# An edge filter moved from a gather pass into a sorting loop, with longer records and deeper buffers, on one Trainium2 core

## Chip, cores and metric

The kernel runs on one core of a Trainium2 (trn2) chip. The metric is the device time of one execution in microseconds. TensorE's clock has two levels, 1.2 and 2.4 GHz; the profile gives the granted one as a share of 2.4 GHz.

## What is computed

Four graph layers run one after the other on 3125 nodes with 48 features and 100000 edges, each followed by a residual and a normalisation. Only the first layer and the records that it shares with the others are touched here:

```python
gate = jax.nn.silu(edge_attr @ F1W + F1b) @ F2W + F2b          # 100000 x 48, edge_attr is 100000 x 40
gate = gate + (ei * (ej @ adapt)).sum(-1, keepdims=True)
cw = jnp.where(distances < CUT, 0.5 * (jnp.cos(jnp.pi * distances / CUT) + 1.0), 0.0)
mj = node_mult[dst]
msg = gate * h[dst] * (cw * mj)[:, None]
agg = jax.ops.segment_sum(msg, src, num_segments=N)
...
for i in range(L):                                             # 4 attention layers
    score = (qi * kj).sum(-1) + 0.1 * (edge_attr * qi[:, :RBF]).sum(-1) + logm[dst]
    es = jnp.exp(jnp.minimum(score - smax[src], 20.0))
    ...
```

The other three layers are two propagations over the weighted adjacency (5 and 10 rounds) and a relation layer that gathers one row an edge.

## The kernel before

**Sorting.** `sort_edges` (L74) counts the edges of each pair of 128-node blocks, fills the record table `REC` with empty records, and then runs the ranking loop: 100 steps of 1000 edges (125 partitions by 8). A step loads the edge attributes into `rec` (SP, L355), adds six numbers an edge from `meta` (VectorE, L430: cut-off CW, weight W, NORM, source lane SL, destination lane DL, row index GIDX), finds each edge's place (TensorE L392, L395 and L401; VectorE L434 to L448) and scatters the 56-number records (224 bytes) into `REC` with eight indirect DMAs on GpSimd (L372). A slot of `rec` is free when its scatters have landed; there are four.

**Groups.** From then on edges stand in 1488 tiles of 128, in 372 groups of four (G). A group's records are one DMA of 128 runs of 896 bytes. `adjacency` (L557) builds the weighted blocks, and writes for each group the one-hot matrices `OHT` (384 KB), which the gate pass and the attention passes read again. Its records come by DMAs that GpSimd issues (L592).

**Gate pass.** `gate_pass` (L1048) runs over the 372 groups with four buffers. SP loads a group's records (L1092) and one-hots (L1096); the one-hots' buffer is free when the adds of four groups before are done (`s_agg`). TensorE, in the order written out in `in_turns`: `places` reads four block numbers into registers and works out the addresses, `turn_attributes` transposes the edge attributes (L1141), `make_gates` of the group before (L1167), `gathers` reads table rows by one-hot products (L1024, three bf16 parts of each table), `filters` (L1159), `add` of three groups before sums the messages by source (L1178). ScalarE copies the attributes, applies Silu (L1117) and keeps sums; VectorE does the rest, the split of the messages into three bf16 parts included (L1193 to L1239).

**Attention.** `attention_pass` (L1334) runs four times over the same groups, with 12 buffers (`laps`), four sets of gather results (KEPT) and the stages lagged by turns. A turn of TensorE is `addresses(n)`, `add(n-5)`, `gathers(n)`, `turn_scores(n-1)` (L1417, L1418, behind a wait for the maximum before), `gather_tops(n-2)` (L1426). A turn of VectorE is keys(n) L1494, products(n) L1499, differences(n-2) L1514, totals(n) L1503, capped(n-2) L1519, top(n-1) L1507. ScalarE makes the messages (L1456), GpSimd splits them (L1474, L1481).

Propagation (`p_row`, read in 512-byte runs from the adjacency) and the relation pass (`l_rec` by SP at L1916, row gathers by GpSimd at L1929) follow; the latter reads the records too.

Of the kernel before, what the change touches and what calls it, by code (L numbers as in the profile page):

```python
# [22 lines left out]
P = 128  # L23
# [20 lines left out]
RW = 56  # L44
META = RW - CW
# [28 lines left out]
def sort_edges(nc, mem, io):  # L74
# [6 lines left out]
    RSLOTS = 4  # L81
    FR = 12
    with ExitStack() as ctx:
# [245 lines left out]
        place = sb("place", [EP, RSLOTS, RT], I32)  # L329
        s_zero = sem("s_zero")  # L330
# [9 lines left out]
        s_dve2 = sem("s_dve2")  # L340
        turned = [ps(f"turned{b}", [NB, RT, P], BF16) for b in range(2)]
        keys = [ps(f"keys{b}", [EP, 2, 512]) for b in range(2)]
        start = [ps(f"start{b}", [EP, RT, NB]) for b in range(2)]
        ea = io["edge_attr_40"].rearrange("(p t) f -> p t f", p=EP)

        with nc.Block() as block:
            @block.sync
            def _(sp):
                sp.wait_ge(s_zero, 1)
# [13 lines left out]
            def _(pool):  # L363
                nc.gpsimd.memset(rec[:], 0.0).then_inc(s_zero, 1)
                with pool.Fori(0, RSTEPS // RSLOTS) as i:
# [12 lines left out]
            @block.scalar  # L378
            def _(act):
                with act.Fori(0, RSTEPS // 2) as i:  # L380
                    for b in range(2):
                        act.wait_ge(s_turned, 2 * i + b + 1)
                        nc.scalar.copy(ohbT[:, b, :, 0:EP], turned[b][:, :, 0:EP]).then_inc(s_evac, 1)

            @block.tensor
            def _(pe):
                with pe.Fori(0, RSTEPS // 2) as i:
                    for b in range(2):

                        pe.wait_ge(s_hot, 4 * i + 2 * b + 2)  # L390
                        for j in range(RT):
                            nc.tensor.transpose(turned[b][:, j, 0:EP], ohb[:, b, j],  # L392
                                                mem["ident_bf"][0:EP, 0:EP])
                        for j in range(RT):
                            last = nc.tensor.matmul(keys[b][:, j // 4, (j % 4) * EP:(j % 4 + 1) * EP],  # L395
                                                    keyp[:, b, j:j + 1].to_broadcast([EP, EP]),
                                                    mem["ident_hf"][0:EP, 0:EP], start=True, stop=True)
                        last.then_inc(s_turned, 1)
                        pe.wait_ge(s_evac, 2 * i + b + 1)
                        for j in range(RT):  # L400
                            last = nc.tensor.matmul(start[b][:, j], ohbT[:, b, j, 0:EP],  # L401
                                                    run[:, :, bass.ds((2 * i + b) * RT + j, 1)],
                                                    start=True, stop=True)
                        last.then_inc(s_rank, 1)

            @block.vector
            def _(dve):
# [14 lines left out]
                def ranks(n, slot, first):  # L422

                    STEPS = 17
# [5 lines left out]
                    v.tensor_copy(rec[:, slot, :, CW:RW], meta[:, cols]).then_inc(s_meta, 1)  # L430

                    dve.wait_ge(s_rank, n + 1)
                    for j in range(RT):
                        ch.note(v.scalar_tensor_tensor(  # L434
                            same[:, j], keys[b][:, j // 4, (j % 4) * EP:(j % 4 + 1) * EP],
                            keyf[:, bass.ds(n * RT + j, 1)], mem["lower"][0:EP, 0:EP],
                            ALU.is_equal, ALU.mult, accum_out=inside[:, j:j + 1]))
                    ch.step(v.tensor_tensor(part[:], start[b][:], ohc[:, b], ALU.mult))
# [13 lines left out]
                in_turns(dve, [(hots, 0), (ranks, 1)], RSLOTS, RSTEPS)  # L452


def constants(nc, mem):

    with nc.sbuf_tensor("diff", [P, P], F32) as diff, nc.semaphore("s_diff") as s_diff, \
# [11 lines left out]
        def _(dve):  # L469
# [6 lines left out]
            dve.wait_ge(s_made, 6)  # L476
# [80 lines left out]
def adjacency(nc, mem):  # L557
# [3 lines left out]
    with ExitStack() as ctx:  # L561
        room = Room(nc, ctx, "a_")
        rec = room.sb("rec", [P, SLOTS, G * RW])
# [22 lines left out]
        with nc.Block() as block:  # L586
            @block.gpsimd
            def _(pool):
                def load(n, b, first):
                    if not first:  # L590
                        pool.wait_ge(s_hot, n - 3)
                    pool.dma_start(rec[:, b], mem["REC_G"][bass.ds(n, 1)].rearrange("g p w -> p (g w)")  # L592
                                   ).then_inc(s_rec[b], 16)
# [54 lines left out]
            def _(dve):  # L648
                v = nc.vector

                def column(b, at):
                    return rec[:, b].rearrange("p (j w) -> p j w", w=RW)[:, :, at:at + 1].to_broadcast([P, G, P])
# [40 lines left out]
def scratch(nc):  # L693
# [10 lines left out]
    for name, shape, dt in (("ident_bf", [P, P], BF16), ("ident_hf", [P, P], F16), ("ident", [P, P], F32),  # L704
                            ("apart", [P, P], BF16), ("upper", [P, P], F32), ("lower", [P, P], F32),
                            ("iota", [P, P], F32)):
# [287 lines left out]
def places(nc, pe, mem, n):  # L994
# [5 lines left out]
    both = values[0]  # L1000
    first = pe.snap(both >> 11)
    s = pe.snap(both - first * FIRST).with_bounds(min_val=0, max_val=(NB - 1) * SW3)
    at = [v.with_bounds(min_val=0, max_val=(NB - 1) * DW) for v in (first, *values[1:])] + [s]
    if not isinstance(n, int):
        for j in range(G):
# [4 lines left out]
    return at  # L1010
# [37 lines left out]
def gate_pass(nc, mem, io):  # L1048

    SLOTS = 4  # L1050
    with ExitStack() as ctx:
        room = Room(nc, ctx, "g_")
        rec = room.sb("rec", [P, SLOTS, G * RW])
        hot = room.sb("hot", [P, SLOTS, G, HOT, P], BF16)
        eaT = room.sb("eaT", [RBF, 2, G * P])
        act_t = room.sb("act_t", [H + 1, 2, G * P])
        msg3 = room.sb("msg3", [P, 2, 3, G, SW], BF16)
        rest = room.sb("rest", [P, G, SW])
# [993 lines left out]
```

## Time and profile before

| | us |
|---|---|
| runs (3) | 16189.14, 16189.44, 16192.79; median 16189.44 |
| profiled execution | 16190.25 |
| its span | 16188.6 |
| TensorE busy in the span | 10350.3 |
| VectorE busy | 7016.7 |
| GpSimd busy | 4152.9 |
| ScalarE busy | 3399.0 |

PE is TensorE's products, PEld its weight loads, DVE VectorE, ACT ScalarE, POOL GpSimd, SP SyncE, which issues most DMAs. An `x` number is a count. An idle time before an instruction stands with what ended it, behind an arrow; "issue" means that the profile shows nothing that it waited for. Busy times of pipelined products are modelled. Averages over the span mix stages with different limits, so each stage is read by itself.

### The profile page before, as it was taken

What the parts mean: (1) busy time and instruction counts of PE and PEld (TensorE: products, weight loads), DVE (VectorE), ACT (ScalarE), POOL (GpSimd) and SP (SyncE); (2) the same over time, 40 slices, a digit from 0 to 9 for tenths busy, and PEclk for the clock granted to TensorE, in tenths of its full rate; (3) what the DMA queues carried; (4) which work ended last, traced back from release to release, by engine and by line L of the source; (5) the groups of instructions that cost most, each with busy time, mean ns of one, the idle gap of its engine ahead of it and who ended that gap; (6) DMA issues with size and microseconds to landing.
All of it is one profiled execution on the core that took longest, in us unless ns stands there. A gap on an engine that the chain in (4) does not pass through costs nothing. (4 is left out here: it accounts for less than half of the span.)

```text
span 16188.6 us, 351073 instructions
## 1 busy us (share of the span) xinstructions
PE 10350.3 (64%) x112144; PEld 7364.0 (45%) x112145; DVE 7016.7 (43%) x20376; ACT 3399.0 (21%) x11659; POOL 4152.9 (26%) x5679
## 2 busy tenths in 40 slices
PE   3443666566666666657577577577698999833332
PEld 2443555444444444457567477477222333433322
DVE  6445888622222222277777677677300000122211
ACT  2001333211111111135345245255000000100000
POOL 2775111100000000024234144144000000177765
PEclk9999777655555555589899799799799999655555
DMA  3112777511111111146456366266699999322278
GB/s 123 33 33 79 244 244 243 171 51 50 51 50 51 50 51 50 50 136 211 122 181 211 98 204 210 92 211 198 162 268 248 290 290 289 94 41 42 42 33 30
DMA packets 2389293, 2157.30 MB, mean 133 GB/s; under 512 B 283482, under 2 KB 2071050, under 8 KB 2389147
## 3 DMA queue, kind: packets, MB, share of 16 engines
q1 hardware_dynamic: 2177338, 1857.20, 40.6%
q0 software_dynamic: 104672, 103.09, 7.0%
q10 hardware_dynamic: 107136, 195.08, 3.3%
q8 instruction: 89, 1.46, 0.0%
q14 instruction: 58, 0.47, 0.0%
HBM read 1742.01 MB, written 411.89 MB: 133 GB/s over the span
## 5 line engine op out<-in xcount | busy, mean ns | idle before, releaser
L1474 POOL TENSOR_TENSOR s_rest<-s_msg 128x196 f32<-128x196 f32 x1488 | 762.2, 512 | 6549.4 <-ACT s_msg L1456 6549.4
L1929 POOL DMA_INDIRECT l_row<-H,l_rec x1488 | 1448.1, 973 | 3369.5 <-DMA l_rec<-REC 2794.1
L1714 PE MATMUL p_acc<-p_row,p_feats 128*48 128x512 f32 (+1 forms) x5600 | 2194.1, 554 | 26.7 <-ACT p_feats L1742 14.0
L1038 PE MATMUL l_sums<-l_msg,l_oh 128*128 128x49 f32 x2976 | 721.0, 417 | 1350.3 <-DVEq L1965 1350.3
L1024 PE MATMUL s_gotd<-m_table_d,s_hot 128*128 x17856 | 1423.7, 206 | 215.3 <-DMA s_hot<-OHT 192.6
L1714 PEld LDWEIGHTS p_acc<-p_row,p_feats 128*48 128x48 f32 x5600 | 682.7, 124 | 1536.8 <-issue 1519.7
L1456 ACT ACTIVATE s_msg<-s_gotd,s_es 128x49 f32<-128x49 f32 x5952 | 1304.3, 303 | 48.7 <-ACT s_es L1449 0.3
L1024 PE MATMUL s_small<-m_table_s,s_hot 128*128 x17856 | 1304.6, 185 | 0.9
L1038 PEld LDWEIGHTS l_sums<-l_msg,l_oh 128*128 128x128 f32 x2976 | 662.6, 328 | 1410.1 <-issue 1410.1
L1207 DVE TENSOR_TENSOR g_gated<-g_gate,g_shift 128x192 f32<-128x192 f32 x372 | 133.1, 358 | 2677.7 <-PE g_gate L1167 2677.7
L1141 PE MATMUL g_eat<-m_ident,g_rec 128*40 128x128 f32 x1488 | 377.2, 409 | 1252.6 <-DMA g_hot<-OHT 1252.6
L1438 PE MATMUL s_sums<-s_msg,s_hot 128*128 128x49 bf16 x5952 | 620.1, 186 | 834.1 <-issue 668.3
L1024 PEld LDWEIGHTS s_gotd<-m_table_d,s_hot 128*128 128x128 bf16 x17856 | 1020.9, 96 | 241.2 <-issue 225.8
L372 POOL DMA_INDIRECT REC<-rec,place x800 | 949.9, 1187 | 256.3 <-issue 242.8
L1507 DVE TENSOR_REDUCE s_tops<-s_mt 128x512 f32 (+1 forms) x1488 | 1013.5, 681 | 0.0
L1024 PEld LDWEIGHTS s_small<-m_table_s,s_hot 128*128 128x128 bf16 x17856 | 1003.1, 97 | 16.4 <-issue 1.3
L1438 PEld LDWEIGHTS s_sums<-s_msg,s_hot 128*128 128x128 bf16 x5952 | 492.0, 96 | 923.3 <-issue 857.7
L1494 DVE SCALAR_TENSOR_TENSOR s_key<-s_rec,s_gotd 128x196 f32<-128x196 f32 x1488 | 533.4, 358 | 847.0 <-PE s_small L1024 847.0
L1417 PE MATMUL s_mt<-s_hot,m_apart 128*128 128x128 bf16 x5952 | 825.1, 219 | 4.7 <-DVE s_tops L1507 4.7
L1418 PE MATMUL s_mt<-m_ident_bf,s_raw 128*128 128x128 bf16 x5952 | 826.8, 220 | 0.0
L682 DVE SCALAR_TENSOR_TENSOR a_acc<-a_acc,m_keep,a_sums 128x256 f32<-128x256 f32 x1488 | 710.8, 478 | 231.3 <-DMA ADJ<-a_acc 174.4
L1963 DVE TENSOR_TENSOR l_msg<-l_row,l_rec 128x192 f32<-128x192 f32 x372 | 136.0, 365 | 1555.9 <-DMA l_row<-H,l_rec 1555.9
(372 smaller groups left out, 22031.5 us busy)
## 6 DMA issues: line engine op xcount, KB each, us to landing
p_row<-ADJ SPq DMA_DIRECT2D x400, 1600.0 KB
s_hot<-OHT SPq DMA_DIRECT2D x1488, 384.0 KB, 3.0
s_rec<-REC SPq DMA_DIRECT2D x1488, 112.0 KB, 2.8
OHT<-a_turned ACTq DMA_DIRECT2D x372, 384.0 KB, 2.6
ADJ<-a_acc SPq DMA_DIRECT2D x1116, 128.0 KB, 1.9
g_hot<-OHT SPq DMA_DIRECT2D x372, 384.0 KB
ADJ<-a_acc ACTq DMA_DIRECT2D x372, 128.0 KB, 1.8
REC<-fill SPq DMA_DIRECT2D x124, 336.0 KB, 3.7
```

Source lines behind the costliest of these rows:

```text
L372: nc.gpsimd.indirect_dma_start(out=mem["REC"], out_offset=bass.IndirectOffsetOnAxis(ap=place[:, b, j:j + 1], axis=0), in_=rec[:, b, j], in ...
L682: v.scalar_tensor_tensor(acc[:, slot], acc[:, (slot - 1) % (SLOTS * G)], mem["keep"][:, bass.ds(n * G + j, 1)], sums[b % 2][:, j], ALU.mul ...
L1024: last = nc.tensor.matmul(out, hot, table[k][:, bass.ds(at, w)], start=(k == 0), stop=(k == 2))
L1038: return nc.tensor.matmul(flat[:, bass.ds(at, SW)], hot, msg, start=False, stop=False, skip_group_check=True)
L1417: nc.tensor.matmul(mt[:, j], mem["apart"][:], hot[:, b, j, 1], start=True, stop=False)
L1418: last = nc.tensor.matmul(mt[:, j], upper(raw[:, b % KEPT, j:j + 1]).to_broadcast([P, P]), mem["ident_bf"][:], start=False, stop=True)
L1438: last = nc.tensor.matmul(sums[:, 0:SW], hot[:, b, j, 2], thirds[k], start=(j == 0 and k == 0), stop=(j == G - 1 and k == 2))
L1456: last = nc.scalar.activation(msg[:, b % KEPT, j], gotd[b % KEPT][:, j, SW:2 * SW], ACT.Copy, scale=es[:, b % 2, j:j + 1])
L1474: nc.gpsimd.tensor_tensor(rest[:, b % KEPT].rearrange("p g w -> p (g w)"), msg[:, b % KEPT].rearrange("p g w -> p (g w)"), upper(msg[:, b ...
L1507: v.tensor_reduce(tops[:, bass.ds(n, 1)], mt[:].rearrange("p j e -> p (j e)"), X, ALU.max).then_inc(s_top, 1)
L1714: last = nc.tensor.matmul(acc[0:H, q, 0:n * P], feats[:, u], block_row[:, u, cols], start=first and u == 0, stop=False, skip_group_check=True)
L1929: nc.gpsimd.indirect_dma_start(out=row[:, b, j], out_offset=None, in_=table, in_offset=bass.IndirectOffsetOnAxis(ap=rec[:, b, j * RW + GID ...
```

## The change

1. The edge filter (two products, Silu) and its product with the cut-off move into the ranking loop, which reads the attributes a second time, transposed by the host (`edge_attr_T`). The 48 gate values are kept in the record, which grows to 104 numbers (416 bytes). `keys` and `start` have one buffer instead of two there.
2. Each pass reads only the numbers that it needs (`numbers`): 512 short runs a group in place of 128 long ones, of 24 bytes in the adjacency, 216 in the gate pass, 196 in attention, 16 in the relation pass.
3. The gate pass has 12 buffers, four gather buffers, the order of `laps`, the split into thirds on GpSimd, and no filter.
4. In attention the stages behind the gathers come a turn later, the block numbers are read ahead of the adds, the address work is cut in two, and the cap is a tensor-tensor operation against a constant tile.

```diff
-RW = 56
-META = RW - CW
+GATES = 56
+RW = GATES + H
+META = GATES - CW
...
+                        sp.dma_start(eaT[:, b].rearrange("f (t p) -> f t p", p=EP),
+                                     io["edge_attr_T"][:, bass.ds((RSLOTS * i + b) * RT, RT)]).then_inc(s_eat[b], 16)
...
                         pool.wait_ge(s_place, RSLOTS * i + b + 1)
+                        pool.wait_ge(s_gated, RSLOTS * i + b + 1)
...
+                def silu(n, slot, first):
+                    half = RT * EP // 2
+                    for k in range(2):
+                        act.wait_ge(s_z, n * 2 + (k + 1))
+                        nc.scalar.activation(hidden[0:H, slot % 2, k * half:(k + 1) * half], zp[k][:], ACT.Silu,
+                                             bias=f1b[:, 0:1]).then_inc(s_silu, 1)
...
+                in_turns(act, [(evacuate, 0), (silu, 0)], RSLOTS, RSTEPS)
...
+                    if past(n, 1):
+                        pe.wait_ge(s_dve2, n * STEPS - (STEPS - READ))
...
+                    for k in range(2):
+                        nc.tensor.matmul(zp[k][:], f1w[:], eaT[:, slot, k * half:(k + 1) * half], start=True, stop=True
+                                         ).then_inc(s_z, 1)
...
+                    pe.wait_ge(s_silu, n * 2 + 2)
+                    if past(n, 1):
+                        pe.wait_ge(s_gated, n)
+                    for j in range(RT):
+                        last = nc.tensor.matmul(gate[:, j], hidden[:, slot % 2, j * EP:(j + 1) * EP], f2w[:],
+                                                start=True, stop=True)
+                    last.then_inc(s_gate, 1)
...
+                in_turns(pe, [(lists, 0), (filters, 0), (starts, 0), (gates, 0)], RSLOTS, RSTEPS)
...
+                    v.tensor_tensor(rec[:, slot, :, GATES:RW], gate[:],
+                                    meta[:, bass.ds(n * RT, RT), 0:1].to_broadcast([EP, RT, H]), ALU.mult
+                                    ).then_inc(s_gated, 1)
-                in_turns(dve, [(hots, 0), (ranks, 1)], RSLOTS, RSTEPS)
+                in_turns(dve, [(hots, 0), (ranks, 1), (weigh, 1)], RSLOTS, RSTEPS)
...
+def numbers(mem, n, a, b):
+    return mem["REC_G"][bass.ds(n, 1)].rearrange("g p (j w) -> p (g j) w", w=RW)[:, :, a:b]
...
-    SLOTS = 4
+    SLOTS = 12
+    KEPT = 4
...
+                    sp.dma_start(rec[:, b], numbers(mem, n, CW, RW)).then_inc(s_in[b], 16)
...
+                    act.wait_ge(s_got, n + 1)
+                    if past(n, KEPT):
+                        act.wait_ge(s_split, n - (KEPT - 1))
+                        act.wait_ge(s_agg, n - (KEPT - 1))
+                    nc.scalar.copy(msg[:, b % KEPT, :, H], got[b % KEPT][:, :, 80])
+                    nc.scalar.copy(ejm[:, b % KEPT], got[b % KEPT][:, :, H:81]).then_inc(s_ej, 1)
...
-                in_turns(pe, [(read_places, 0), (turn_attributes, 0), (make_gates, 1), (gathers, 0), (filters, 0),
-                              (add, 3)], SLOTS)
+                laps(pe, [(offsets, 0), (add, 4), (addresses, 0), (gathers, 0)], SLOTS)
...
+                laps(pool, [(less_high, 0), (less_middle, 0)], SLOTS)
...
+                laps(dve, [(crossed, 0), (shifted, 1), (shifts, 0), (times_h, 1), (cut_off, 0)], SLOTS)
...
-                laps(pe, [(addresses, 0), (add, 5), (gathers, 0), (turn_scores, 1), (gather_tops, 2)], SLOTS)
+                laps(pe, [(offsets, 0), (add, 6), (first_addresses, 0), (gather_tops, 3), (turn_scores, 2),
+                          (other_addresses, 0), (gathers, 0)], SLOTS)
...
-                laps(act, [(keep_sums, 5), (exponent, 2), (messages, 2)], SLOTS)
+                laps(act, [(keep_sums, 6), (exponent, 3), (messages, 3)], SLOTS)
...
-                    v.tensor_scalar(diff[:, b % 2], diff[:, b % 2], CAP, None, ALU.min).then_inc(s_diff, 1)
-                laps(dve, [(keys, 0), (products, 0), (differences, 2), (totals, 0), (capped, 2), (top, 1)], SLOTS)
+                    v.tensor_tensor(diff[:, b % 2], diff[:, b % 2], mem["cap"][:], ALU.min).then_inc(s_diff, 1)
+                laps(dve, [(keys, 1), (differences, 3), (products, 1), (capped, 3), (totals, 1), (top, 2)],
+                     SLOTS)
...
+                    sp.dma_start(rec[:, b], numbers(mem, n, NORM, GATES)).then_inc(s_in[b], 16)
```

## Rows read from the trace of the kernel before

**Rows 1.** Busy time by stage: stretch, length, engines (instructions), clock, DMA share, GB/s.
```profile
0.00:254.00 254.00, 59.58 (x880) 33.66 (x881) 174.39 (x162) 89.33 (x43) 3.05 (x13) 1.00 0.47 176
254.00:1462.00 1208.00, 560.28 (x3200) 510.77 (x3200) 507.02 (x2900) 98.90 (x100) 951.47 (x801) 1.00 0.20 33
1519.00:3100.00 1581.00, 1057.47 (x7440) 866.10 (x7440) 1318.44 (x2605) 606.14 (x744) 199.63 (x372) 0.76 0.71 243
3172.00:6880.00 3708.00, 2467.69 (x18600) 1577.88 (x18600) 995.93 (x4093) 527.95 (x1116) 0.00 (x0) 0.50 0.16 51
7017.00:7937.00 920.00, 703.23 (x17732) 670.71 (x17732) 695.33 (x2218) 454.11 (x2207) 376.55 (x736) 0.99 0.66 206
```
**Rows 2.** Timeline, gate pass: start, length, engine, line, idle before.
```profile
6800.22 0.39 PE L1024 MATMUL g_got<-m_table_d,g_hot 128*128 x3
...
6801.49 1.94 PE L1159 MATMUL g_zp<-g_eaT,g_f1w 40*48 40x512 f32 x2
...
6803.36 0.68 PE L1178 MATMUL g_sums<-g_msg,g_hot 128*128 128x49 bf16 x12
...
6804.20 0.33 SPq L1096 DMA_DIRECT2D g_hot<-OHT  x1
...
6807.34 1.01 PE L1141 MATMUL g_eat<-m_ident,g_rec 128*40 128x128 f32 x4 [3.30 <-DMA g_hot<-OHT]
...
6808.28 1.94 PE L1167 MATMUL g_gate<-g_f2w,g_act_t 49*128 49x48 f32 x8
```
**Rows 3.** Waits of SP's queue, whole span: total us, times, longest.
```profile
SPq L1096 <- PE g_sums L1178: 3265.2, 368, 14.0
```
**Rows 4.** Busy time in the steady part of an attention pass.
```profile
7200.00:7800.00 600.00, 451.90 (x11914) 436.10 (x11912) 468.47 (x1492) 305.37 (x1488) 254.80 (x498) 1.00 0.68 210
```
**Rows 5.** Timeline of two turns of attention.
```profile
7500.23 0.68 DVE L1507 TENSOR_REDUCE s_tops<-s_mt 128x512 f32 x1
...
7502.44 0.18 PE L1438 MATMUL s_sums<-s_msg,s_hot 128*128 128x49 bf16 x1 [0.57 <-issue]
...
7503.77 0.36 DVE L1494 SCALAR_TENSOR_TENSOR s_key<-s_rec,s_gotd 128x196 f32<-128x196 f32 x1 [0.50 <-PE s_small L1024]
...
7504.94 0.68 DVE L1507 TENSOR_REDUCE s_tops<-s_mt 128x512 f32 x1
```
**Rows 6.** TensorE's sequencer, 7500 to 7505: ns least/median/most, first and last start.
```profile
L1415 PEldq EVENT_SEMAPHORE  x2: 51/51/51, 7501.0 to 7503.3; - x2
...
L996 PEldq TENSOR_LOAD <-m_where x2: 330/330/331, 7501.3 to 7504.0; - x2
```
**Rows 7.** Timeline, ranking loop: first two steps, and one scatter later.
```profile
263.11 1.01 PE L392 MATMUL turned<-m_ident_bf,ohb 125*25 125x125 bf16 x8
...
266.34 3.54 PE L401 MATMUL start<-run,ohbT 25*125 x16 [1.17 <-ACT ohbT L383]
...
269.81 1.02 PE L392 MATMUL turned<-m_ident_bf,ohb 125*25 125x125 bf16 x8
...
1420.30 1.19 POOL L372 DMA_INDIRECT REC<-rec,place  x1 [0.31 <-issue]
```
**Rows 8.** Groups by line: busy us, mean ns, idle before.
```profile
L1474 POOL TENSOR_TENSOR s_rest<-s_msg 128x196 f32<-128x196 f32 x1488 | 762.2, 512 | 6549.4 <-ACT s_msg L1456 6549.4
...
L1207 DVE TENSOR_TENSOR g_gated<-g_gate,g_shift 128x192 f32<-128x192 f32 x372 | 133.1, 358 | 2677.7 <-PE g_gate L1167 2677.7
```
**Rows 9.** DMA rate: fill, start of an attention pass, propagation in 25 us slices.
```profile
20.00:120.00 100.00, 25.43 (x760) 22.09 (x760) 66.29 (x100) 80.02 (x38) 0.00 (x0) 1.00 0.97 366
...
7020.00:7032.00 12.00, 9.50 (x128) 8.38 (x128) 5.39 (x17) 1.08 (x5) 1.03 (x2) 0.74 1.03 369
...
GB/s 290 290 290 290 282 182 290 290 290 290 290 162 290 290 290 285 0 31 290 290 290 290 290 290 290 290 290 290 290 290 290 290 290 290 290 290 290 290 290 290
```
**Rows 10.** Busy time in the relation nodes.
```profile
13900.00:14000.00 100.00, 99.65 (x275) 55.30 (x274) 6.15 (x12) 22.81 (x37) 0.00 (x0) 0.50 0.00 0
```
**Rows 11.** Timeline of SP's queue at the ranking loop's first loads.
```profile
257.75 4.25 SPq L355 DMA_DIRECT2D rec<-in_edge_attr  x2
```

More of the change, by code:

```diff
@@ L340, in sort_edges @@
         s_dve2 = sem("s_dve2")
+        s_w = sem("s_w")
+        s_eat = [sem(f"s_eat{b}") for b in range(RSLOTS)]
+        s_z = sem("s_z")
+        s_silu = sem("s_silu")
+        s_gate = sem("s_gate")
+        s_gated = sem("s_gated")
         turned = [ps(f"turned{b}", [NB, RT, P], BF16) for b in range(2)]
-        keys = [ps(f"keys{b}", [EP, 2, 512]) for b in range(2)]
-        start = [ps(f"start{b}", [EP, RT, NB]) for b in range(2)]
+        keys = ps("keys", [EP, 2, 512])
+        start = ps("start", [EP, RT, NB])
+        zp = [ps(f"zp{k}", [H, RT * EP // 2]) for k in range(2)]
+        gate = ps("gate", [EP, RT, H])
         ea = io["edge_attr_40"].rearrange("(p t) f -> p t f", p=EP)
@@ L379, in _, with evacuate @@
             def _(act):
[L380 to L383, printed above, removed]
+                def evacuate(n, slot, first):
+                    act.wait_ge(s_turned, n + 1)
+                    nc.scalar.copy(ohbT[:, slot % 2, :, 0:EP], turned[slot % 2][:, :, 0:EP]).then_inc(s_evac, 1)
+                def silu(n, slot, first):
[4 more added lines that the diff above has]
+                                             bias=f1b[:, 0:1]).then_inc(s_silu, 1)
@@ L385, in _ @@
+                act.wait_ge(s_w, 64)
+                act.wait_ge(s_zero, 2)
+                in_turns(act, [(evacuate, 0), (silu, 0)], RSLOTS, RSTEPS)
             @block.tensor
             def _(pe):
[L387 to L404, printed above, removed]
@@ new lines, in lists @@
+                def lists(n, slot, first):
+                    b = slot % 2
+                    pe.wait_ge(s_hot, n * 2 + 2)
+                    for j in range(RT):
+                        nc.tensor.transpose(turned[b][:, j, 0:EP], ohb[:, b, j], mem["ident_bf"][0:EP, 0:EP])
+                    if past(n, 1):
+                        pe.wait_ge(s_dve2, n * STEPS - (STEPS - READ))
+                    for j in range(RT):
+                        last = nc.tensor.matmul(keys[:, j // 4, (j % 4) * EP:(j % 4 + 1) * EP],
+                                                keyp[:, b, j:j + 1].to_broadcast([EP, EP]),
+                                                mem["ident_hf"][0:EP, 0:EP], start=True, stop=True)
+                    last.then_inc(s_turned, 1)
@@ new lines, in filters, with starts @@
+                def filters(n, slot, first):
+                    pe.wait_ge(s_eat[slot], loaded(n, slot, 16, RSLOTS))
+                    pe.sem_inc(s_tick, 1)
+                    half = RT * EP // 2
+                    for k in range(2):
+                        nc.tensor.matmul(zp[k][:], f1w[:], eaT[:, slot, k * half:(k + 1) * half], start=True, stop=True
+                                         ).then_inc(s_z, 1)
+                def starts(n, slot, first):
+                    pe.wait_ge(s_evac, n + 1)
+                    pe.sem_inc(s_tick, 1)
+                    for j in range(RT):
+                        last = nc.tensor.matmul(start[:, j], ohbT[:, slot % 2, j, 0:EP],
+                                                run[:, :, bass.ds(n * RT + j, 1)], start=True, stop=True)
+                    last.then_inc(s_rank, 1)
@@ L1145, in gathers @@
-                def gathers(n, b, first):
-                    if past(n, 2):
-                        pe.wait_ge(s_msg, n - 1)
-                    for j in range(G):
-                        gather(nc, got[b % 2][:, j, 0:81], hot[:, b, j, 0], mem["table_d"], at[j], 81)
-                        last = gather(nc, got[b % 2][:, j, 81:113], hot[:, b, j, 1], mem["table_s"], at[G], GD)
-                    last.then_inc(s_got, 1)
-                def filters(n, b, first):
-                    pe.wait_ge(s_eac, n + 1)
-                    if past(n, 1):
-                        pe.wait_ge(s_silu, n)
-                    pe.sem_inc(s_tick, 1)
-                    nc.tensor.matmul(zp[:], f1w[:], eaT[:, b % 2], start=True, stop=True).then_inc(s_z, 1)
@@ L1161, in make_gates @@
-                def make_gates(n, b, first):
-                    pe.wait_ge(s_silu, n + 1)
-                    if past(n, 2):
-                        pe.wait_ge(s_msg, n - 1)
-                    pe.sem_inc(s_tick, 1)
-                    for j in range(G):
-                        last = nc.tensor.matmul(gate[b % 2][:, j * H:(j + 1) * H], act_t[:, b % 2, j * P:(j + 1) * P],
-                                                f2w[:], start=True, stop=True)
-                    last.then_inc(s_gate, 1)
```

276 lines of the change are left out of this document (133 added, 143 removed).

## The prediction, made before the changed kernel was built

> **What bounds the kernel now.** I read a table of busy time per stage first [rows 1], and only then the stages that the change touches. The profiled execution took 16190.25 us, 1.65 us more than its span of 16188.6; the median of the three runs is 16189.44, so the sum below is made against 16190 and needs no correction. Five stages matter: counting and filling (254 us), the ranking loop (1208 us, 100 steps), the adjacency (1581 us), the gate pass (3708 us, 372 groups of four tiles) and four attention passes (920 us each, 372 groups). In the table the reader is to see that no engine is full in the gate pass: TensorE is busy for 2468 of 3708 us, VectorE for 996, DMA for 0.16. A stage like that waits on a round trip.
>
> The round trip shows in one group [rows 2]. TensorE adds group n at 6803.36, only then does SP send for the one-hots that reuse that buffer (6804.20), and TensorE idles 3.30 us until they land (6807.34). SP waited 3265 us in 368 waits on those adds [rows 3]: with four buffers and an add three groups behind, the loads have no lead. A group takes 3708/372 = 9.97 us.
>
> Attention has 12 buffers, and its loads lead. Its group takes 600/(1492/6) = 2.41 us [rows 4], with VectorE busy for 468.5/248.7 = 1.88 us of it. What sets 2.41 is a loop over two turns [rows 5, 6]: VectorE's maximum ends at 7500.23 + 0.68 = 7500.91; TensorE's sequencer passes the wait on it (L1415) at 7501.0, loads the block numbers (L996, 0.33 us, at 7501.3) and works out addresses; the adds start at 7502.44, after 0.57 us of idle marked issue; the gathers follow, the keys start at 7503.77, and the maximum of that turn ends at 7504.94 + 0.68 = 7505.62. That is 4.71 us for two turns.
>
> The ranking loop is GpSimd's: eight scatters of 1.19 us with 0.30 us (here 0.31) ahead of each [rows 7] make 11.93 us a step, or 1193 of the stage's 1208 us.
>
> **The change part by part.**
>
> *Gate pass.* It loses per group: four fp32 transposes, the filter product, four fp32 gate products (1.01, 1.94 and 1.94 us [rows 2]), two ScalarE passes, and about half of VectorE's eleven operations. What stays on TensorE is 24 bf16 gathers (from 6800.22 until the filter product starts at 6801.49, 1.27 us) and 12 adds (0.68 us) [rows 2], all at the clock of 0.50 [rows 1]. The splitting into thirds goes to GpSimd, idle in that stage: two subtractions of 0.51 us as in attention [rows 8]. Twelve buffers take the round trip away. What is late next? Three candidates.
> (a) DMA. The one-hots stay 128 runs of 3072 bytes; the record is now 512 runs of 216 bytes instead of 128 of 896. No row shows 216-byte runs at full load, so I bound them: propagation reads 512-byte runs at 290 GB/s, 28.2 ns for each on one of 16 engines, and the fill writes 2688-byte runs at 366 GB/s, 117.5 ns [rows 9]. A line through both gives 7.2 ns + 0.041 ns a byte: 16.1 ns for 216 bytes, 133 for 3072. A group costs (512 x 16.1 + 128 x 133)/16 = 1.58 us. If a short run cost as much as a 512-byte one, 1.97 us; if nothing, 1.06. I take the line, since its value for today's load (1.42 us) lies near the 1.38 that 369 GB/s at the head of an attention pass gives [rows 9].
> (b) The four gather buffers. From the end of the gathers of n: ScalarE's two copies 0.6, VectorE's cross product and, a turn T later, its sum and product (operations of at most 0.36 us [rows 8]) about T + 1.2, GpSimd 1.1, the add issued 0.1 later, addresses 0.55, gathers 0.85. That is T + 4.4 and must fit into four turns: T = 1.47.
> (c) TensorE itself: at 2.4 GHz about half of 2.0 us, plus the idle of the addresses; about 1.2 to 1.5.
> All three lie close together, so I take 1.70, a little over the largest, with 1.5 and 2.1 as ends. An attention pass takes 920 us where 372 x 2.41 is 897, so 23 us go into its start (24 groups of straight-line code, buffers still empty) and its drain; I take 35 here. New stage 372 x 1.70 + 35 = 667: **-3041 us** (-2893 to -3115).
>
> *Attention.* The keys move a turn behind the gathers, maximum, differences and messages one further; the number load stands ahead of the adds, and the address work is cut in two around the transposed scores. The loop over two turns loses most of its links, since the keys no longer follow the gathers in the same turn. What is late next is VectorE: 1.88 us of work [rows 4] plus about 0.1 while the differences wait for the gathered maxima. The cap as a tensor-tensor operation can only take from that 1.88. The record's 512 runs of 196 bytes make the DMA 1.55 us by the line, covered. TensorE's 1.8 us (2.41 less the 0.57 of idle [rows 5]) is the next thing under it. I take 1.95; ends are 1.85 and 2.41, no gain at all. Over the 348 groups that run in the loop: 348 x 0.46 x 4 = **-640 us** (-780 to 0).
>
> *Ranking.* Each step gains two filter products of 500 columns, eight gate products, two Silu passes, one VectorE product of 384 columns and a 160 KB load; GpSimd's scatters get longer rows but no more of them, and wait for one more semaphore, with everything behind them on GpSimd being scatters. VectorE today waits for a scatter of four steps ago, so it and TensorE run three steps ahead: only throughput counts. TensorE's step when nothing else holds it is 269.81 - 263.11 = 6.70 us, of which 1.17 is the wait for ScalarE's copy [rows 7]; the filters now fill that wait. 5.53 + 2 x 1.94 x 500/512 + 2 x 1.94 (eight gates cost twice the four of [rows 2]) = 13.2 us, some 0.7 less where products follow each other without their 0.2 us of drain: 12.5, against GpSimd's 11.93. The granted clock reads 1.00 there, but eight 125-column transposes take 1.01 us, which is the lower level; relation_nodes shows TensorE busy for 99.65 of 100 us and still at 0.50 [rows 10], so I do not count on the higher one. **+60 us**; 0 if the clock rises (about 10 us, covered), +130 at the full sum.
>
> *The rest.* The fill grows from 41.7 to 77.4 MB: 35.7 MB at 366 GB/s is 98 us. Today it needs 114 us at that rate and so ends before 135; it will end before 235, under VectorE's work, which lasts until the stage's end at 254 [rows 1]: nothing, by some 20 us of cover, and every us beyond it would count. The adjacency and the relation pass read 512 runs of 24 and 16 bytes for 128 of 896. GpSimd issues the adjacency's loads and is busy for 200 of 1581 us with 372 of them [rows 1], 0.54 us of 4.25 a group; at four times that it still has half of its time. Nothing, with -60 to +100 as ends. The memset of `hidden` comes once and is left out.
>
> Sum: 16190 - 3041 - 640 + 60 = 12,569, or **12,570 us**.
>
> **Rivals.**
> 1. *Attention does not gain.* Something that I have not seen keeps the turn at 2.41, for example the messages of n - 4, which the gathers wait for and which now come a turn later. For it: at 1.95 they are ready only about 0.1 us before the gathers ask. Time 12,570 + 640 = 13,210.
> 2. *The gate pass stays at 1.2 GHz.* For it: the 0.50 of [rows 1] all through the stage, with TensorE two thirds busy. Against it: attention holds 0.99 with idle stretches of 0.57 us [rows 5], and the long idle of 3.30 us goes. The group would be about 2.1 us by the rows at 0.50, so 12,720. In the Trainium skill, "TensorE: Matmul & The Clock Gate", part "What's actually happening", says that the throttled state is the default and that activity releases it; by that page alone the idle that goes would bring the higher level.
> 3. *Short runs cost as much as 512-byte ones.* The gate turn is then 2.0 and attention, at 1.97 of DMA, about 2.05: 372 x 0.3 + 1392 x 0.1 = +250, 12,820. The Trainium skill, "DMA: Bandwidth & Descriptors", Specifications, puts the least transfer for line rate at 512 bytes and says that smaller ones are read, modified and written. No row of before shows short runs at full load, so the trace neither bears it out nor refutes it; the rule speaks against the change.
> 4. *Slower.* SP spends time on each load by its runs: 1000 runs of 160 bytes held it 2.1 us back to back [rows 11]. Attention and gate pass together are 1488 x 2.41 + 372 x 9.97 = 7295 us; over 1860 groups they break even at 3.92 us a group, so at 3.6 us for the 512 runs, 7.0 ns a run against 2.1 measured. At 8 ns (4.1 us and 0.33 for the other load) the time is 16190 + 60 + 1860 x 0.51 = 17,200. Little speaks for it.
> 5. *The change does not do what it says.* The gate pass may keep a round trip in a place that I have not seen, for instance ScalarE's copies waiting for the adds, and stop at 3 us a group: 13,050.
>
> **How the numbers follow.** Forecast 0.51 (12,350 to 12,800), rival 1 0.17, rival 2 0.14, rival 3 0.10, rival 4 0.01, rival 5 0.05, still faster 0.02. The range 12,350 to 13,250 takes in rivals 1 to 3 and 5 and leaves out their upper tails. Faster by over 0.2% (about what a measurement of this kernel can tell from no change) 0.985, within 0.005, slower 0.01.
>
> **What would show it.** Gate pass: about 670 us, no DMA wait ahead of TensorE, SP waiting little. Attention: VectorE's keys with no wait on the gathers, 95% busy, 1.95 us a group. Ranking: GpSimd's gap over 0.30 us once a step, TensorE nearly full, 12.5 us a step. Adjacency and relation pass as long as before. I am wrong if attention's maximum still waits on the sequencer, if the 512-run loads hold up the gathers, or if a step of the ranking loop takes 14 us.

## The result, and the profile after

The changed kernel takes 12577.68 us (median of eight runs, 12575.47 to 12585.8); it was predicted at 12,570. The ratio to the kernel before is 0.777, with a 95% interval of 0.776 to 0.7778. One of eight executions of the kernel before fell in a slower state of the chip (18695.93 us) and is left out of the ratio. The profiled execution's span is 12577.6 us, 3611.0 less than before. The table cuts both spans at the first and last starts of the same instructions, as the views of the single lines give them.

| stretch | before, us | after, us | change | predicted |
|---|---|---|---|---|
| start to the last scatter of the ranking loop | 1460.6 | 1525.1 | +64.5 | +60 |
| adjacency, first to last accumulation | 1560.4 | 1543.0 | -17.4 | 0 |
| gate pass, first to last gather | 3692.2 | 626.6 | -3065.6 | -3041 |
| first key of attention to first propagation product | 4469.7 | 3896.6 | -573.1 | -640 |
| propagation | 2382.0 | 2368.7 | -13.3 | 0 |
| all between and behind them | 2623.7 | 2617.6 | -6.1 | 0 |

The sum is off by 10 us because misses of both signs cancel: attention gave 67 us less than predicted, the gate pass 25 more, and 31 came from the adjacency and propagation, for which nothing was predicted. So the total alone proves little about the steps.

Busy time of the changed kernel by stretch, columns as in [rows 1] (TensorE, its weight loads, VectorE, ScalarE, GpSimd, granted clock, DMA share, GB/s): ranking loop, adjacency, gate pass, its steady part, steady part of an attention pass.

```profile
400.00:1400.00 1000.00, 1000.00 (x4168) 734.09 (x4168) 436.47 (x2405) 186.76 (x240) 759.99 (x641) 1.00 0.26 60
1587.00:3137.00 1550.00, 1087.17 (x7440) 887.38 (x7440) 1316.65 (x2604) 606.23 (x744) 275.71 (x369) 0.74 0.68 222
3220.00:3856.00 636.00, 514.44 (x13384) 469.57 (x13385) 447.62 (x1860) 220.35 (x1115) 395.90 (x744) 0.94 0.98 295
3300.00:3840.00 540.00, 435.51 (x11954) 398.96 (x11955) 401.73 (x1662) 197.11 (x997) 354.21 (x665) 1.00 1.02 310
4100.00:4700.00 600.00, 590.28 (x14449) 544.11 (x14448) 538.27 (x1807) 402.36 (x1807) 308.59 (x602) 1.00 0.94 248
```

VectorE has five operations a group in the gate pass and six in attention, so a group takes 540/(1662/5) = 1.625 us there (9.97 before) and 600/(1807/6) = 1.99 us here (2.41 in [rows 4]). In the gate pass DMA reads 1.02 and no engine is full; in attention TensorE is busy for 98% and VectorE for 90%; in the ranking loop TensorE is busy all the time.

**Gate pass.** Timeline, the first gathers of three groups and SP's loads between them; below it SP's waits in the steady part (total us, times, longest) and two DMA issues (KB each, median us to landing).

```profile
3640.71 0.27 PE L1113 MATMUL g_got<-m_table_d,g_hot 128*128 x3 [0.26 <-issue]
...
3641.92 0.18 PE L1226 MATMUL g_sums<-g_least,g_hot 128*128 128x49 bf16 x1
...
3642.27 0.34 SPq L1175 DMA_DIRECT2D g_hot<-OHT  x1
...
3642.36 0.27 PE L1113 MATMUL g_got<-m_table_d,g_hot 128*128 x3 [0.26 <-issue]
...
3643.92 0.27 PE L1113 MATMUL g_got<-m_table_d,g_hot 128*128 x3 [0.27 <-issue]
```
```profile
SPq L1175 <- PE g_sums L1226: 65.9, 192, 0.6
```
```profile
g_hot<-OHT SPq DMA_DIRECT2D x332, 384.0 KB, 4.2
g_rec<-REC SPq DMA_DIRECT2D x332, 108.0 KB, 4.0
```

The 3.30 us ahead of TensorE's first product [rows 2] and SP's 3265 us of waiting [rows 3] are gone: SP waits 65.9 of 540 us, and what it sends lands 4.2 us later, while it is sent eight turns (13 us) ahead of its use. A turn is 1.56 us (3642.36 less 3640.71 is 1.65, 3643.92 less 3642.36 is 1.56; the trace shows 1.56 for eight or nine turns in a row), with 0.26 us in which TensorE waits for nothing that the profile names: its sequencer works out addresses there.

**Attention.** Timeline of three turns, VectorE's keys and differences and TensorE's adds; below it the branch at the end of TensorE's loop of 12 groups (ns, first and last start).

```profile
4313.38 0.36 DVE L1534 SCALAR_TENSOR_TENSOR s_key<-s_rec,s_gotd 128x196 f32<-128x196 f32 x1
...
4315.30 0.36 DVE L1534 SCALAR_TENSOR_TENSOR s_key<-s_rec,s_gotd 128x196 f32<-128x196 f32 x1
...
4315.59 0.20 PE L1477 MATMUL s_sums<-s_msg,s_hot 128*128 128x49 bf16 x1 [0.32 <-issue]
...
4316.41 0.16 DVE L1554 TENSOR_TENSOR s_diff<-s_raw,s_small 128x4 f32<-128x4 f32 x1 [0.75 <-PE s_small L1465]
...
4317.91 0.36 DVE L1534 SCALAR_TENSOR_TENSOR s_key<-s_rec,s_gotd 128x196 f32<-128x196 f32 x1
```
```profile
L850 PEldq COMPARE_BRANCH  x1: 217/217/217, 4314.6 to 4314.6; - x1
```

The keys no longer wait for the gathers, as they did in [rows 5]. An ordinary turn is 1.92 us (4313.38 to 4315.30); the one at the branch is 2.61 (4315.30 to 4317.91), in which VectorE waits 0.75 us for TensorE's gathered maxima, and the one behind it 2.22. These two turns in twelve lift the mean from 1.91 to 1.99.

**Ranking loop.** Timeline of one step on TensorE, and GpSimd's scatters at its end (compare [rows 7]).

```profile
814.41 3.56 PE L441 MATMUL zp<-eaT,f1w 40*48 40x500 f32 x4
...
817.90 3.55 PE L448 MATMUL start<-run,ohbT 25*125 x16
...
821.38 3.59 PE L458 MATMUL gate<-f2w,hidden 49*125 49x48 f32 x16
...
824.22 1.19 POOL L396 DMA_INDIRECT REC<-rec,place  x1 [0.30 <-issue]
824.91 1.02 PE L426 MATMUL turned<-m_ident_bf,ohb 125*25 125x125 bf16 x8
...
825.86 1.12 PE L430 MATMUL keys<-m_ident_hf,keyp 125*125 125x125 f16 x8
826.90 1.90 PE L441 MATMUL zp<-eaT,f1w 40*48 40x500 f32 x2
...
827.56 1.19 POOL L396 DMA_INDIRECT REC<-rec,place  x1 [0.67 <-DVE rec L488]
```

A step is 826.90 less 814.41, 12.49 us, with products back to back; GpSimd's scatters wait 0.67 us (0.98 in the step before) once a step, 0.30 else.

### The profile page after: what moved, and what is told of

The parts are those of the page before. It is cut to its first block and busy times, and to the rows that moved or that the text cites. A ratio compares the mean times of both kernels' runs of the same rounds, so it can differ in the third digit from the quotient of the medians.

```text
span 12577.6 us, 340621 instructions
## 1 busy us (share of the span) xinstructions
PE 9307.9 (74%) x108936; PEld 6743.9 (54%) x108937; DVE 6371.3 (51%) x18244; ACT 3383.0 (27%) x11859; POOL 4629.7 (37%) x6424
## 5 line engine op out<-in xcount | busy, mean ns | idle before, releaser
L1521 POOL TENSOR_TENSOR s_least<-s_rest 128x196 bf16<-128x196 f32 x1488 | 763.4, 513 | 116.7
L706 PE MATMUL a_sums<-a_hd_weighted,a_hs_wide 128*128 128x128 f32 x2976 | 767.3, 390 | 0.0
L658 POOL DMA_DIRECT2D a_rec<-REC x372 | 278.2, 748 | 1301.1 <-DVE a_hd_weighted L735 1194.6
L1842 DVE SCALAR_TENSOR_TENSOR p_fT<-p_acc,p_add 48x512 f32<-48x512 f32 (+1 forms) x70 | 38.7, 616 | 1381.7 <-PE p_acc L1755 1381.7
```

The lines of the kernel that those rows point to most:

```text
L706: last = nc.tensor.matmul(sums[b % 2][:, j, P:2 * P], hs_wide[:, b % 2, j], hd_weighted[:, b % 2, j], start=True, stop=True)
L1521: nc.gpsimd.tensor_tensor(least[:, b % KEPT].rearrange("p g w -> p (g w)"), rest[:, b % KEPT].rearrange("p g w -> p (g w)"), upper(rest[:, ...
```

## The experiments

### What holds the gate pass now

Three candidates stood close together in the prediction: DMA, the four gather buffers, TensorE itself.

```diff
-                    sp.dma_start(hot[:, b].rearrange("p g k c -> p (g k c)"),
+                    sp.dma_start(hot[:, b].rearrange("p g k c -> p (g k c)")[:, 0:half],
...
-                        gather(nc, got[b % KEPT][:, j, 0:81], hot[:, b, j, 0], mem["table_d"], at[b][j], 81)
+                        gather(nc, got[b % KEPT][:, j, 0:81], hot[:, b, j % 2, 0], mem["table_d"], at[b][j], 81)
```

> The gate pass loads only the first half of each group's one-hot matrices (192 KB instead of 384) and uses it for both halves; the output of that pass is therefore left incomplete. A group takes 1.625 us in the changed kernel. Theory S (TensorE's own instruction stream: gathers, adds and the address work between them, 1.56 us a turn and 0.78 us more at the loop's branch, every 12 turns): nothing changes, 1.62 us a group and the kernel's time within 10 us. Rival D (DMA, candidate a of the prediction, whose share reads 1.02 in that stage): a group's DMA falls from 1.6 to about 1.06 us, and the group to 1.5 or less, so at least 45 us less. Rival R (the four gather buffers, candidate b): nothing changes either, and the next run separates it from S.

12573.35 us, 4 less. Busy time of the steady part and the one-hots' issue, as above:

```profile
3300.00:3840.00 540.00, 436.35 (x11974) 399.71 (x11975) 400.75 (x1662) 197.22 (x998) 355.17 (x666) 1.00 0.74 187
```
```profile
g_hot<-OHT SPq DMA_DIRECT2D x328, 192.0 KB, 2.5
```

The DMA share falls from 1.02 to 0.74 and the landing from 4.2 to 2.5 us, and VectorE still does 1662 operations in 540 us. DMA is not the bound, though it reads full; in the next run it moves 330 GB/s instead of 310 and reads 1.09.

```diff
-                    at[b] = other_places(pe, mem, n, at[b], first_places(pe, mem, n, at[b]))
+                    at[b] = [0] * (G + 1)
```

> In the gate pass the gathers read the table at fixed places, so that the address work of TensorE's sequencer between the adds and the gathers is left out (the number load stays); the output of that pass is not the reference's. Theory S: the turn loses the 0.35 us of idle ahead of the gathers, 1.625 to about 1.27 us, 130 us in the loop's 348 groups, and a further 20 to 30 us from the first 24 groups, unless the next bound lies above that. Rival D: nothing, 1.6 us a group. Rival R: falls only to about 1.47 us, 55 us.

12521.85 us, 56 less; the group takes 400/(1305/5) = 1.533 us. The third run has both edits.

> Both edits of the two runs before at once. Theory S with DMA as the next bound: where the fixed places alone stop at some 1.6 us, this one goes on to about 1.27; where they alone reach 1.27, this one is no faster by more than 10 us. Rival R: both stop at about 1.47 us a group.

12513.36 us; 400/(1323/5) = 1.512 us. Busy time in the second run and in the third, and then TensorE's wait ahead of the gathers in 300 us of each, in the same order (total us, times, longest):

```profile
3300.00:3700.00 400.00, 333.71 (x9409) 299.16 (x9406) 315.15 (x1305) 154.82 (x785) 281.64 (x522) 1.00 1.09 330
```
```profile
3300.00:3700.00 400.00, 337.73 (x9516) 302.67 (x9517) 313.90 (x1323) 156.64 (x793) 284.16 (x529) 1.00 0.79 203
```
```profile
PEld g_got L1113 <- DMA g_hot<-OHT: 70.2, 194, 0.5
```
```profile
PEld g_got L1113 <- DMA g_hot<-OHT: 57.9, 162, 0.8
```

The address work sets the turn (theory S): without it the turn falls, with half of the DMA it does not. But it stops 0.24 us short of the 1.27 that S alone expected, after the 55 us that rival R named, and DMA explains only 0.02 of that. The four gather buffers do not explain the rest: in both runs VectorE's last read of a buffer had ended some 2 us before the gathers that reuse it (median over 240 groups: 2.2 and 2.1 us), and TensorE's adds wait for GpSimd's split for only 0.2 and 7.8 of 400 us. That R's number came out is a coincidence. What holds the turn now is SP, which issues the loads. Timeline of SP's queue in the third run:

```profile
3500.53 0.55 SPq L1172 DMA_DIRECT2D g_rec<-REC  x1
3501.27 0.47 SPq L1176 DMA_DIRECT2D g_hot<-OHT  x1
3502.01 0.55 SPq L1172 DMA_DIRECT2D g_rec<-REC  x1
```

SP needs 3502.01 less 3500.53, 1.48 us, for a group's two loads (1.52 on average, with its own branch), and from 3300 to 3700 us it waits for nothing in either run, where in the changed kernel it waited 48.8 us. So it falls behind: one-hots that it sent 13 us ahead of their use now leave 5.6 us ahead, and 3.0 us with half of them, just the time that they need to land, and TensorE waits for them as the profile says. No run gave SP less to issue; what is shown is its queue without a wait.

### How much of the gate pass the buffers made

```diff
-    SLOTS = 4
+    SLOTS = 12
...
-                        sp.wait_ge(s_agg, n - 3)
+                        sp.wait_ge(s_agg, n - (SLOTS - 1))
```

> The kernel before, with 12 load buffers in its gate pass instead of 4 and nothing else; the filter, the fp32 gate products and VectorE's split stay in the pass. Theory: two things made the 9.97 us of a group, the round trip (3.30 us of idle ahead of the transposes) and the work of the filter on TensorE. With buffers alone the loads lead, the 3.30 us go and the group takes about 6.6 us at the lower clock: the stage 2470 us, the kernel about 14,950. If the higher clock comes with it, 3.5 to 5 us a group and 13,800 to 14,350. Rival: the round trip was only named by the profile and another one, through the split and the adds three groups behind, keeps the group above 8 us: over 15,450.

14898.75 us, against 16209.96 for the kernel before on the same chip: 1311 less. Busy time in its gate pass:

```profile
3400.00:5400.00 2000.00, 2000.00 (x15445) 1295.18 (x15443) 825.14 (x3399) 437.48 (x927) 0.00 (x0) 0.50 0.25 78
```

A group takes 2000/(3399/11) = 6.47 us (the loops' bodies grow with the buffers, from four groups to twelve). Buffers alone turn a round trip into a full TensorE, and stop there. The other 1750 us of the gate pass's gain come with the work that left TensorE, and with its clock, which no run took apart: here it is busy for 2000 of 2000 us and the granted clock is still 0.50 (1.2 GHz); in the changed kernel, busy for 81%, it is 1.00.

### What made attention faster, and what holds it now

```diff
-                laps(pe, [(offsets, 0), (add, 6), (first_addresses, 0), (gather_tops, 3), (turn_scores, 2),
-                          (other_addresses, 0), (gathers, 0)], SLOTS)
+                laps(pe, [(offsets, 0), (first_addresses, 0), (other_addresses, 0), (add, 5), (gathers, 0),
+                          (turn_scores, 1), (gather_tops, 2)], SLOTS)
...
-                laps(dve, [(keys, 1), (differences, 3), (products, 1), (capped, 3), (totals, 1), (top, 2)],
-                     SLOTS)
+                laps(dve, [(keys, 0), (products, 0), (differences, 2), (totals, 0), (capped, 2), (top, 1)],
+                     SLOTS)
```

> The changed kernel with the stages of attention in the order and with the lags of before (all of the address work ahead of the adds, keys right behind the gathers); the short runs of the loads and the cap as a tensor-tensor operation stay. Theory: the order alone made the gain of attention, so its group goes back from 1.99 to about 2.40 us, and the kernel to some 13,150 us. Rival: the shorter loads or the other form of the cap made a part of it: the group stays below 2.2 us and the kernel below 12,870.

13154.5 us, 577 more: the whole of the 573 us that attention gained. The short runs and the form of the cap (0.20 us where it was 0.26) gave nothing that can be seen. The next two runs ask which engine is full in the new order.

```diff
-                laps(dve, [(keys, 1), (differences, 3), (products, 1), (capped, 3), (totals, 1), (top, 2)],
+                laps(dve, [(keys, 1), (differences, 3), (products, 1), (totals, 1), (top, 2)],
```

> Attention without the cap (VectorE's minimum with 20, 0.20 us a group, is left out, with the wait that goes with it). Theory P (TensorE's instruction stream is what is full in the loop: 590 of 600 us busy, 1.91 us a turn and about 1 us at the loop's branch every 12 turns): less than 0.04 us a group, the kernel down by 0 to 50 us. Rival V (the prediction's step: VectorE is late next, its work and its wait for the gathered maxima): the group falls by 0.15 to 0.20 us, the kernel by 200 to 270 us.

12565.0 us, 13 less, for 293 us of VectorE's work left out.

```diff
-                    at[b] = at[b], first_places(pe, mem, n, at[b])
...
-                    at[b] = other_places(pe, mem, n, *at[b])
+                    at[b] = [0] * (G + 1)
```

> Attention with the gathers of its tables at fixed places, so that TensorE's sequencer does no address work for them (the number load stays); the output of attention is not the reference's. Theory P: the loop's group falls from 1.99 to about 1.85 to 1.90 us, where VectorE's 1.79 us of work and its wait for the maxima stand, 130 to 190 us over four passes, and the first 24 groups of each pass, which take 3.3 us, go towards 2.0, some 120 us more: 12,270 to 12,330 us. Rival V: nothing in the loop, only the first 24 groups gain: about 12,460 us.

12189.51 us, 388 less. Busy time in the steady part:

```profile
4150.00:4650.00 500.00, 500.00 (x13360) 488.48 (x13358) 471.81 (x1672) 370.42 (x1670) 285.39 (x557) 1.00 0.99 275
```

A group takes 500/(1672/6) = 1.79 us, and the long turns behind the branch are gone too. TensorE's stream is the bound (theory P), and it gave more than P expected: I had put VectorE's wait for the maxima at 1.85 to 1.90, but that wait was TensorE's lateness and went with it.

### The ranking loop

```diff
-                        nc.tensor.matmul(zp[k][:], f1w[:], eaT[:, slot, k * half:(k + 1) * half], start=True, stop=True
-                                         ).then_inc(s_z, 1)
+                        nc.tensor.matmul(zp[k][:, 0:8], f1w[:], eaT[:, slot, k * half:k * half + 8], start=True,
+                                         stop=True).then_inc(s_z, 1)
```

> The changed kernel with the filter's first product and its Silu in the ranking loop on 16 of each step's 1000 columns (the rest of the filter is left out, so the gates are not the reference's). Theory: TensorE is full in a step, 12.49 us, with 3.5 us in those products; without them GpSimd is the bound again, eight times 1.49 us, and a step takes 11.93 to 12.2 us: 30 to 56 us less, 12,520 to 12,550. Rival: GpSimd's longer wait once a step (0.66 to 0.98 us ahead of a scatter, for VectorE's copy) is its own and stays: a step over 12.4 us and no gain.

12523.76 us, 54 less. Busy time, and what ended GpSimd's idle time ahead of a scatter (us, times):

```profile
400.00:1400.00 1000.00, 786.47 (x4323) 742.22 (x4324) 447.08 (x2490) 117.96 (x252) 796.99 (x667) 1.00 0.27 62
```
```profile
  issue: 242.3, 795
  DVE rec L488: 16.7, 2
```

TensorE has room again and GpSimd waits for VectorE's copy twice in the whole loop: the step, 1000/(667/8) = 12.0 us, is back at GpSimd's eight scatters.

### A faster version, and two that are not

In the first 24 groups of a pass, which run as straight-line code, gathers alone take over 2 us where they take 1 us in the loop: the address work stands between the products. Timeline of the changed kernel, first and last gathers of such a group, and then of one in the loop:

```profile
4051.33 0.43 PE L1113 MATMUL s_gotd<-m_table_d,s_hot 128*128 x3
...
4053.25 0.23 PE L1113 MATMUL s_small<-m_table_s,s_hot 128*128 x3
...
4314.28 0.29 PE L1113 MATMUL s_gotd<-m_table_d,s_hot 128*128 x3
...
4315.03 0.23 PE L1113 MATMUL s_small<-m_table_s,s_hot 128*128 x3
```

```diff
-    start = -(-(most + slots) // slots)
+    start = -(-max(most, slots) // slots)
...
-    if not isinstance(n, int):
+    if True:
         for j in range(2):
             for base in mem["table_d_at"]:
                 pe.to_reg(at[j] * 2 + base)
```

> The changed kernel; in the gate pass and in attention 12 groups instead of 24 run as straight-line code ahead of the loop, and their table addresses are put into registers ahead of the gathers, as in the loop (without that the gathers of a group take 2.1 us there, with the address work between the products, and 0.9 in the loop). Theory: the first 24 groups of a pass, 3.3 us each in attention and 2.55 in the gate pass, go to about 2.0 and 1.65: 31 us in each attention pass, 22 in the gate pass, some 145 us together, 12,430 us. Rival: what makes those groups long is that they are the first ones, with buffers still empty and instructions coming from memory, and the kernel gains less than 40 us.

12449.25 us, 128 less: the first 24 groups of an attention pass take 55 us instead of 77, of the gate pass 44 instead of 61. The edit does two things at once, but in eight of the first twelve groups of attention, which still run as straight-line code, the gathers now take 0.98 us, so the place of the address work was the cause there.

```diff
+    with engine.Fori(0, (count // slots - start) // by) as i:
+        for k in range(by):
+            for b in range(slots):
+                turn(slots * by * i + (slots * (start + k) + b), b, by * i + (start + k))
```

> The same, and TensorE's loop of the gate pass and of attention has 60 groups in its body instead of 12, so that it branches 6 times a pass where the changed kernel branches 29 times. Theory: each branch costs about 1.0 us of attention's turns and 0.78 of the gate pass's, so 24 branches fewer in each pass take 24 x 4 x 1.0 + 24 x 0.78 = 115 us off: about 12,315 us. Rival: the longer body makes each branch dearer, or lets the engine wait for its instructions, and gives back more than half of it: over 12,370.

13050.3 us (13041.38 to 13061.7; ratio to the kernel before 0.806, 0.8047 to 0.8074), 601 more than with 12 groups in the body. The rival won, by far. The last two runs have 24 groups in the body, and 12 again.

> As the run before with the longer loop, but with 24 groups in the body instead of 60. In the run with 60 the queue that brings instructions moved 795 packets (13.0 MB) where the kernel with 12 groups in the body moved 70 (1.15 MB), and the turns of attention were uneven, up to 4 us. Theory: a body that is not kept by the engine has to be fetched again on every round, and 24 groups are too long as well: several hundred packets, 12,700 us or more. Rival: 24 groups still fit, the packets stay near 70 and 15 branches fewer in each pass take 15 x (4 x 1.0 + 0.78) = 72 us off: about 12,380.

> The kernel with 12 straight-line groups and their addresses in registers once more, timed in rounds: 12,440 to 12,455 us if the single look stands, 0.768 to 0.770 of the kernel before and some 1.0% less than the changed kernel's 12,577.68.

24 groups: 13330.23 us (ratio 0.8227, 0.8214 to 0.824). 12 groups: 12448.8 us (12446.77 to 12452.56, ratio 0.7685, 0.7674 to 0.7695), 1.0% under the changed kernel. The instruction queue's packets, MB and share over the whole execution, with 12 groups in the body and with 24:

```profile
q8 instruction: 70, 1.15, 0.0%
```
```profile
q8 instruction: 892, 14.61, 0.5%
```

With 24 groups, 13.5 MB more come in 75 rounds (15 in each of five passes): 180 KB a round, in packets of 16.4 KB, and with 60 groups 396 KB a round. That goes with the length of the body, so I take it that the whole body comes each time. With 12 groups (some 90 KB, an estimate at that rate) nothing is fetched again. TensorE's branch in the gate pass (ns, least, median and most), with 12 groups and with 24:

```profile
L850 PEldq COMPARE_BRANCH  x30: 81/213/223, 3270.3 to 3835.4; - x30
```
```profile
L850 PEldq COMPARE_BRANCH  x12: 3407/4586/5760, 3287.1 to 3817.3; - x12
```

The branch is only about half of the loss. In attention the turn at it takes 9.22 us on average instead of 2.60, 6.6 more, and the 23 turns between branches 2.26 instead of 1.95, 7.2 more a round, with the same register work. The instruction packets come all through the round, about one in 5 us; that TensorE waits for them between the branches too is argued and not shown.

The Trainium skill, "Runtime: NRT & Kernel Launch", section "Instruction fetch mechanics", gives TensorE 128 KiB for instructions, filled in blocks of 16 KiB. 90 and 180 KB lie on either side of that, and the runs agree with it. The same section of the Trainium skill says that a branch whose target is outside the current window of two pages waits for a DMA. With 24 groups the branch does wait, 4.6 us; with 12, whose body is longer than two blocks, it takes 0.21 us and nothing is fetched, so here the window is wider, and the measurement decides.

## Why the prediction was right, and where it was wrong

**Gate pass, -3041 (measured -3066): the size right, the bound wrong.** The round trip was the cause, and 1.70 us a group was close to 1.625. But I took it "a little over the largest" of three, and the largest was DMA (a), 1.58: half of the one-hots changed nothing. The failed step is (c), TensorE at "1.2 to 1.5", which halved the busy time and added "the idle of the addresses" without counting it: it is 1.56 a turn and 0.78 more around the branch of every twelfth, 1.625. (b), at 1.47, did not bind: the buffers came free 2 us early in the very runs that stop at 1.53 and 1.51. What stops them, SP's 1.48 us for the loads of a group, was not among the three.

**The runs of the DMA.** The line of 7.2 ns and 0.041 ns a byte gave 16.1 ns for 216 bytes and 133 for 3072. In the trace's packet records of the steady gate pass the medians are 16 and 121 ns (mean 139.5 for the long ones). Short runs cost by their bytes and a small constant, so rival 3 falls: the 512 bytes that "DMA: Bandwidth & Descriptors" of the Trainium skill names in its Specifications show as no step in these reads (16 ns for 216 bytes, and in propagation 27 for 512, 34 there in the kernel before).

**Clock.** Rival 2 did not come: 1.00 in the steady pass. My argument against it, that the long idle goes, was no reason: without that idle, the kernel before with 12 buffers stays at 0.50 with TensorE busy throughout. Nor do those rows bear out what I drew from the Trainium skill's "TensorE: Matmul & The Clock Gate", part "What's actually happening"; the measurement decides. What held the lower level there was not tried.

**Attention, -640 (measured -573): mechanism right, next bound wrong.** The order made all of the gain (e5_old_order). The failed step is "what is late next is VectorE": its work is 538.27/(1807/6) = 1.79 us, and leaving 0.20 of it out gave 13 us over four passes. TensorE, which I put as "the next thing under it" at 1.8, is what is full: 1.91, and 0.08 for the branch. 1.99 in place of 1.95 over 1392 groups is 56 of the 67 us missed. My 1.8 was the turn less its idle, and the address work that moved beside other products still takes TensorE's issue. Rival 1 fell.

**Ranking loop, +60 (measured +64.5): right.** 12.49 us a step with TensorE full, and without 984 columns 54 us back. The granted clock reads 1.00 as before, and eight transposes still take 1.02 us, so the prices taken from the rows held. 55 us are the loop, from first to last scatter; the rest is the later first scatter (277.9 for 268.4), which I had not counted.

**Taken as hidden.** The fill's last packet starts at 218 us, inside the 254 us of VectorE's work: nothing, as predicted (the fill is 79.2 MB by its packets, not 77.4; 2 us more at the rate that I used). The adjacency, put between -60 and +100, gave 17 us; VectorE's idle time ahead of its accumulations fell from 231.3 us (174.4 for the writes of `ADJ`) to this:

```profile
L747 DVE SCALAR_TENSOR_TENSOR a_acc<-a_acc,m_keep,a_sums 128x256 f32<-128x256 f32 x1488 | 710.7, 478 | 215.6 <-DMA ADJ<-a_acc 162.1 <-PE a_sums L706 3.7 <-issue 0.2
```

so 12 us are a shorter wait for DMA, in a stretch that moves 222 GB/s instead of 243 [rows 1]. The relation pass is as long as before. Propagation's 13 us have no cause that I found. Rivals 4 and 5 did not come: SP's issue of a group's records went from 0.33 us to 0.55 with the 512 runs, far from the 3.6 at which rival 4 breaks even, and the round trip did not come back elsewhere. But SP is what the gate pass meets next.

## What to carry to other kernels

When a round trip goes, ask for the next bound in the engine's whole instruction stream, with its register work and the branch of its loop, not only in its busy time, and count the engine that issues the loads among them; a DMA share of 1.02 was no bound here, and leaving a load or an address out tells in one run. Stages that are kept apart by one more turn are cheap wherever buffers allow it. Unroll only to what the engine can hold: 24 groups in the body instead of 12 cost 881 us.

## What I had not expected

A DMA share over 1 with room left: in the steady gate pass 1.02 and 1.625 us a group, and with the same loads 1.09 and 1.533 us when TensorE asked sooner. A TensorE busy for 2000 of 2000 us at a granted clock of 0.50, through a whole stage and not only the 100 us of [rows 10]. And the price of a loop whose code is not kept: 60 groups in the body, with six branches a pass in place of 30, lost 601 us, and 24 groups, with 15 branches, lost more.
